# Attention in a transformer layer: dead corners of the early and late probability tiles share transposes, 9 per head in place of 12

## The diff under test

The key blocks are laid out in the order 3, 2, 1, 0, 4, 5, 6, 7, and the queries of the early tile with them. Then key block j of the early tile has live rows only up to (j + 1) * 32, and those rows are dead in block 5 + j of the late tile. For j = 0 to 2, three DMAs per head copy the live rows of the early tile over the dead rows of the late one; a transpose of such a block turns both. So the sets of transposes are three of three: late blocks 0 to 2; late 3, early 3, late 4; and the merged blocks. The third set waits for the copies and stands after the second half of the keys' projection. The late tile's scores, maximum and exponential now come first. The gather is cut in two: blocks 3 and 4 of both channel halves, then the others; each block has as many columns as before.

```diff
+BLOCKS = (3, 2, 1, 0, 4, 5, 6, 7)
+SLOTS, MERGED = 9, 3
-TURNS = ((0, 0), (1, 0), (1, GT))
+TURNS = (((1, 0), (1, 1), (1, 2)), ((1, 3), (0, 3), (1, 4)), ((1, 5), (1, 6), (1, 7)))
+TURN_SLOTS = (slice(0, 6, 2), slice(6, 9), slice(1, 6, 2))
+GATHER_FIRST, GATHER_REST = (3, 4), (0, 1, 2, 5, 6, 7)
...
+            def merge_tiles(h):
+                sp.wait_ge(exp_done, QT * (h + 1))
+                for g in range(MERGED):
+                    rows = slice(g * OWN_IN_BLOCK, (g + 1) * OWN_IN_BLOCK)
+                    sp.dma_start(prob_tile(1)[rows, (JB - MERGED + g) * P:N],
+                                 prob_tile(0)[rows, g * P:MERGED * P]).then_inc(merged, 16)
...
             for h in range(STEPS[0], HEADS):
...
+                if h + 2 >= HEADS:
+                    merge_tiles(h)
                 if h + 2 < HEADS:
                     for part in ("k0", "q", "k1"):
...
                             swap(swapped[:, g, c], turn[:, g, c, 1, :], k_swapped[g][c])
+                        if part == "k0" and h >= 0:
+                            merge_tiles(h)
...
             def turn_probs(h, i):
...
+                if i == 0:
+                    pe.wait_ge(exp_done, nth(h, 1))
+                    if h >= 1:
+                        pe.wait_ge(pt_lo, turn_count(h - 1, 2))
+                elif i == 1:
+                    pe.wait_ge(exp_done, QT * (h + 1))
+                    if h >= 1:
+                        pe.wait_ge(pt_lo, turn_count(h - 1, 1))
+                else:
+                    pe.wait_ge(merged, 16 * MERGED * (h + 1))
+                    pe.wait_ge(pt_lo, turn_count(h, 0))
...
             for h in range(HEADS - 2):
-                for t in range(h == 0, QT):
-                    score(h, t)
+                if h == 0:
+                    score(0, 1)
+                else:
+                    score(h, 1)
+                    score(h, 0)
...
                     turn_probs(h, 1)
-                    turn_probs(h, 2)
                     if pair_done:
                         queries(h + 2)
                     keys(h + 2, 1)
+                    turn_probs(h, 2)
                 else:
...
                     turn_probs(h, 1)
-                    turn_probs(h, 2)
                     if pair_done:
                         project(h - 2)
                     keys(h + 2, 1)
+                    turn_probs(h, 2)
                     for k in range(KC):
-                        gather(h // 2, k)
+                        gather(h // 2, k, GATHER_FIRST)
+                    for k in range(KC):
+                        gather(h // 2, k, GATHER_REST)
```

More of the change, by code:

```diff
@@ L30 @@
 PROB_AT = [0, TILE_KEYS[0]]
+BLOCKS = (3, 2, 1, 0, 4, 5, 6, 7)
+SLOTS, MERGED = 9, 3
+Q_AT = (P, 0)
 E, R = 6, 16
@@ L57, in work_order @@
     h = HEADS
-    uses += [("t2", h - 2), ("o", h - 4), ("o", h - 3), ("y", h - 4), ("y", h - 3), ("g0", h // 2 - 1), ("g1", h // 2 - 1)]
+    uses += [("o", h - 4), ("o", h - 3), ("y", h - 4), ("y", h - 3), ("g0", h // 2 - 1), ("g1", h // 2 - 1)]
     uses += [("o", h - 2), ("o", h - 1), ("bias", 0), ("y", h - 2), ("y", h - 1)]
@@ L84, in build @@
         rot_q = sb("rot_q", [P, 2, OWN])
-        mask = sb("mask_t", [P, N])
+        mask = sb("mask_t", [P, sum(TILE_KEYS)])
         turn = sb("turn", [P, 2, CHUNKS, 2, CH])
@@ L95, in build @@
         inv_sum = sb("inv_sum", [P, 4, QT])
-        pT_early = hi_lo("pT_early", [P, 2, GT, OWN])
-        pT_late = hi_lo("pT_late", [P, 2, GT, P])
+        pT = hi_lo("pT", [P, 2, SLOTS, P])
         gT = hi_lo("gT", [P, KC, 2, OWN])
@@ L154, in build @@
             "c_in", "ident_in", "tables_in", "late_table_in", "mask_in", "sum_in", "late_in"))
+        merged = sem("merged")
         wmod_in = [sem(f"wmod_in{n}") for n in range(3)]
@@ L200, in last_use, with turn_bank, nth @@
             return use[kind, h] - len(work) + 1
[L203 to L206, removed]
+        def turn_bank(i):
+            return turned[i % 2][:, 0:len(TURNS[i]) * P]
+        def nth(h, t):
+            return QT * h + (t if h == 0 else QT - 1 - t) + 1
         def turn_count(h, i):
@@ L211, in pt_place @@
         def pt_place(x, h, i):
-            t, j0 = TURNS[i]
-            return pT_late[x][:, h % 2] if j0 else pT_early[x][:, h % 2, :, t * P:(t + 1) * P]
+            return pT[x][:, h % 2, TURN_SLOTS[i], :]
         def prob_tile(t):
@@ L291, in _ @@
             sp.dma_start(rot_k[:, :, CH:N], rot_k_v[:, :, CH:N]).then_inc(late_table_in, 16)
-            sp.dma_start(mask[:, N - CH:N], dram["mask"]).then_inc(mask_in, 16)
+            sp.dma_start(mask[:, 0:CH], dram["mask_first"]).then_inc(mask_in, 16)
+            sp.dma_start(mask[:, N:N + CH], dram["mask_last"]).then_inc(mask_in, 16)
             sp.dma_start(bv[:, :], dram["L0_attn_bv"]).then_inc(mask_in, 16)
@@ L430, in score @@
                 if h >= 1:
-                    pe.wait_ge(max_done, QT * (h - 1) + t + 1)
-                    if t == 0 and h < HEADS - 1:
-                        pe.wait_ge(pt_lo, turn_count(h - 1, 2))
+                    pe.wait_ge(max_done, nth(h - 1, t))
                 else:
@@ L451, in turn_probs @@
             def turn_probs(h, i):
[L452 to L461, removed]
-                    pe.wait_ge(htok_ok, JB)
@@ L468, in turn_probs, with gather @@
+                if h == 0 and i < 2:
+                    pe.wait_ge(htok_ok, JB)
+                out_ps = turn_bank(i)
+                for n, (t, j) in enumerate(TURNS[i]):
+                    at = PROB_AT[t] + j * P
+                    mm = nc.tensor.transpose(out_ps[:, n * P:(n + 1) * P], probs[:, at:at + P], ident[:, :])
                 mm.then_inc(t_ready, 1)
-            def gather(p, k):
-                out_ps = claim(f"g{k}", p)[:, :].rearrange("p (e q) -> p e q", e=2)
+            def gather(p, k, blocks):
+                out_ps = claim(f"g{k}", p) if blocks is GATHER_FIRST else bank(f"g{k}", p)
+                out_ps = out_ps[:, :].rearrange("p (e q) -> p e q", e=2)
@@ L473, in gather @@
                 if p == 0:
                     pe.wait_ge(htok_ok, JB)
[L475 to L478, removed]
-                    for n, (x, z) in enumerate(PASSES):
-                        seen = pT_early[z][:, :, j, at:OWN] if j < GT else pT_late[z][:, :, j - GT, at - P:P]
-                        mm = nc.tensor.matmul(out_ps[:, :, at:OWN], h_tok[x][:, j, k * P:(k + 1) * P], seen,
-                                              start=j == 0 and n == 0, stop=j == JB - 1 and n == 2)
@@ L483, in gather @@
-                mm.then_inc(work_ready, 1)
+                pe.wait_ge(pt_lo, turn_count(2 * p + 1, 1 if blocks is GATHER_FIRST else 2))
+                for j in blocks:
+                    late = max(j - GT, 0) * OWN_IN_BLOCK
+                    to = P if j >= GT else P + (j + 1) * OWN_IN_BLOCK
+                    slot = 2 * j if j <= GT else 2 * (j - GT) - 1
+                    for n, (x, z) in enumerate(PASSES):
+                        seen = pT[z][:].rearrange("p e s q -> p e (s q)")[:, :, slot * P + late:slot * P + to]
+                        mm = nc.tensor.matmul(out_ps[:, :, late:to], h_tok[x][:, j, k * P:(k + 1) * P], seen,
+                                              start=j == GATHER_FIRST[0] and n == 0, stop=j == GATHER_REST[-1] and n == 2)
@@ L485, in values @@
+                if blocks is GATHER_REST:
+                    mm.then_inc(work_ready, 1)
             def values(h, chunks=range(KC)):
@@ L508, in project @@
                     for n, (x, z) in enumerate(PASSES):
-                        mm = nc.tensor.matmul(out_ps[:, t * DIM:(t + 1) * DIM], oT[x][:, e, t * P:(t + 1) * P],
+                        mm = nc.tensor.matmul(out_ps[:, t * DIM:(t + 1) * DIM], oT[x][:, e, Q_AT[t]:Q_AT[t] + P],
                                               weight_at("o", z, h, e, slice(0, DIM)), start=n == 0, stop=n == 2)
@@ L573, in _ @@
                     keys(h + 2, 1)
+                    turn_probs(h, 2)
                     for k in range(KC):
-                        gather(h // 2, k)
+                        gather(h // 2, k, GATHER_FIRST)
+                    for k in range(KC):
+                        gather(h // 2, k, GATHER_REST)
                         if (h, k) == (HEADS - 3, 0):
-                            for t in range(QT):
-                                score(h + 1, t)
+                            score(h + 1, 1)
+                            score(h + 1, 0)
             h = HEADS - 2
[L581 to L584, removed]
+            turn_probs(h, 0)
+            turn_probs(h, 1)
+            score(h + 1, 1)
+            score(h + 1, 0)
+            turn_probs(h, 2)
             values(h - 2)
             values(h - 1)
+            project(h - 2)
             turn_probs(h + 1, 0)
-            project(h - 2)
             turn_probs(h + 1, 1)
-            turn_probs(h + 1, 2)
             project(h - 1)
             for k in range(KC):
-                gather(h // 2, k)
```

(97 more changed lines are left out.)

## The computation

```python
# x: (2, 1024, 256); 16 heads of 128; h = layernorm(x) * (1 + ca) + sa
q = rotary(h @ Wq + bq) * 128 ** -0.5        # (2, 16, 1024, 128)
k = rotary(h @ Wk + bk)
v = h @ Wv + bv
sim = where(causal, -max, q @ k.T)           # key later than query: masked
out = softmax(sim) @ v
x = x + ga * (concat_heads(out) @ Wo + bo)
```

## Where the time went without the edit

| | |
|---|---|
| time, median of 3 runs | 246.62 us (245.89 to 246.79) |
| profiled execution (one of its own), span of its slowest core, core 4 | 253.6 us |
| its spans on cores 0 to 3 (granted clock) | 241.6, 238.8, 242.7, 242.2 us (0.985, 0.968, 0.977, 0.993) |
| its spans on cores 4 to 7 (granted clock) | 253.6, 251.4, 242.5, 244.6 us (0.866, 0.876, 0.979, 0.965) |
| busy on core 4: TensorE, VectorE, ScalarE, GpSimd | 95%, 76%, 53%, 62% |
| TensorE on core 2, 64 to 142 us | busy 78.00 of 78.00 us |
| all waits of TensorE on core 2 that the profile lists, longest source | 3.6 us, three times, scores for the low part of the queries |

### One profiled run, no edit

The page is one execution under the profiler, slowest core; times in us unless marked ns, Lnnn a source line. Parts: engine busy times, 40 slices in busy tenths (PEclk is TensorE's granted clock), DMA queues, the critical chain, the costliest instruction groups (busy, mean ns, idle before and its releaser), DMA issues. The chain is left out here.

```text
span 253.6 us, 4088 instructions; the slowest of 8 cores (238.8 to 253.6 us)
## 1 busy us (share of the span) xinstructions
PE 240.5 (95%) x1340; PEld 215.0 (85%) x1340; DVE 191.8 (76%) x342; ACT 135.5 (53%) x266; POOL 156.1 (62%) x139
## 2 busy tenths in 40 slices
PE   6799699999999999999999999999999999999984
PEld 4767587898999998999899889999899898888872
DVE  3585969899987488918994689948894996895474
ACT  5176666626563475427652756347544663872441
POOL 2050637698875766778558867796669846857200
PEclk9688888888888888888888888888899999999999
DMA  5998253760265314440454025321530154110001
GB/s 135 216 265 273 59 142 97 219 167 0 52 173 131 99 41 109 119 128 5 105 141 128 0 55 154 83 83 41 149 88 16 44 148 103 43 43 0 3 1 41
DMA packets 22213, 24.72 MB, mean 97 GB/s; under 512 B 3904, under 2 KB 16688, under 8 KB 22192
## 3 DMA queue, kind: packets, MB, share of 16 engines
q1 hardware_dynamic: 22048, 24.46, 36.4%
q10 hardware_dynamic: 144, 0.00, 0.0%
HBM read 13.70 MB, written 0.26 MB: 55 GB/s over the span
## 5 line engine op out<-in xcount | busy, mean ns | idle before, releaser
L249 POOL TENSOR_TENSOR turn<-turn,swapped 128x512 f32<-128x512 f32 x31 | 41.4, 1336 | 23.4 <-DMA swapped<-turn 23.3
L254 POOL TENSOR_TENSOR kT_lo<-turn,kT_hi 128x512 fp32r<-128x512 f32 x29 | 39.1, 1356 | 19.3 <-ACT kT_hi L691 19.1
L892 DVE SCALAR_TENSOR_TENSOR turn<-work,bk_t,rot_k 128x1024 f32<-128x1024 f32 x32 | 40.9, 1278 | 4.8 <-PE work L411 2.9
L679 ACT ACTIVATE probs<-probs,neg_max 128x512 f32<-128x512 f32 (+1 forms) x32 | 30.0, 938 | 21.9 <-DVE neg_max L882 21.3
L882 DVE CUSTOM_DVE_ANT_0 probs<-scores,mask_t 128x512 f32<-128x512 f32 (+1 forms) x32 | 30.3, 952 | 6.7 <-PE scores L447 6.6
L911 DVE TENSOR_TENSOR gT_lo<-work,gT_hi 128x512 fp32r<-128x512 f32 x15 | 10.3, 690 | 26.1 <-ACT gT_hi L701 26.1
L701 ACT ACTIVATE gT_hi<-work 128x512 fp32r<-128x512 f32 x15 | 9.0, 599 | 34.6 <-PE work L481 34.6
L684 ACT ACTIVATE pT_early_hi<-turned 128x512 fp32r<-128x512 f32 x32 | 19.0, 597 | 12.7 <-PE turned L465 12.6
L481 PE MATMUL work<-pT_early_hi,h_tok_hi 128*128 128x512 f32 (+1 forms) x64 | 24.6, 384 | 0.4 <-DVE pT_early_lo L906 0.4
L906 DVE TENSOR_TENSOR pT_early_lo<-turned,pT_early_hi 128x512 fp32r<-128x512 f32 x32 | 21.6, 684 | 3.0 <-ACT pT_early_hi L684 2.9
L481 PE MATMUL work<-pT_early_hi,h_tok_lo 128*128 128x512 f32 (+1 forms) x64 | 23.8, 373 | 0.0
(11 more groups left out here) (183 smaller groups left out, 657.4 us busy)
## 6 DMA issues: line engine op xcount, KB each, us to landing
swapped<-turn SPq DMA_DIRECT2D x64, 128.0 KB, 2.3
wk_raw<-in_L_attn_Wk SPq DMA_DIRECT2D x8, 256.0 KB, 2.9
wq_raw<-in_L_attn_Wq SPq DMA_DIRECT2D x8, 256.0 KB, 3.7
swapped_q<-turn_q SPq DMA_DIRECT2D x32, 64.0 KB, 2.0
wv_raw<-in_L_attn_Wv SPq DMA_DIRECT2D x8, 256.0 KB, 3.0
wo_raw<-in_L_attn_Wo SPq DMA_DIRECT2D x8, 256.0 KB, 3.3
swapped<-in_x SPq DMA_DIRECT2D x4, 256.0 KB, 5.5
wmod_late<-in_L_wmod SPq DMA_DIRECT2D x2, 512.0 KB, 9.7
```

The lines of the kernel that those rows point to most:

```text
L249: engine.tensor_tensor(k_turned(h % 2, c), k_turned(h % 2, c), swapped[:, h % 2, c, :], ALU.add).then_inc(k_added, 1)
L254: engine.tensor_tensor(kT[1][:, h % 2, at], k_turned(h % 2, c), kT[0][:, h % 2, at], ALU.subtract).then_inc(k_lo, 1)
L679: nc.scalar.activation(prob_tile(t), prob_tile(t), ACT.Exp, bias=neg_max[:, h % 2, t:t + 1], scale=-1.0, accum_out=row_sum[:, h % 2, t:t + ...
L892: nc.vector.scalar_tensor_tensor(out=turn[:, h % 2, c], in0=src, scalar=bk[:, h:h + 1], in1=rot_k[:, :, c * CH:(c + 1) * CH], op0=ALU.add, ...
```

## Forecast, written ahead of the run

TensorE was taken as the bound; 14 steps each losing about 1.8 to 2.2 us, net of saved transposes, add 25 to 30 us, a little less at both ends, with little counted for clock: 272 us, range 252 to 292 us.

## On the chip

The kernel now needs 23.3% more time.

The changed kernel took 305.33 us (median of all 4 runs, 302.95 to 309.08) against 246.70 us before (245.89 to 247.92): 1.2332 times as long, with an interval of 1.2251 to 1.2412. Ratios and intervals, and the times given for the experiments, are of runs in which neither die ran at a lower clock than the other; a median that takes in other runs is called one of all runs.

The account below looks back on a forecast made before the run.

Parts of the forecast that it names:

- 48 transposes less remove 4.2 us: On TensorE, the claimed bound: transposes take 0.088 us each, so 48 fewer remove 4.2 us.
- The copies, issued behind two swaps at 0.55 us each and landing after 2.0 us, cost a wait of 2.5 us in even and 2.0 us in odd steps: Before the third set of transposes: TensorE waits for the last copy, some 2.5 us in even steps, 2.0 us in odd.
- the way to a faster kernel: In the DMA queue: small copies issue and land far faster than swaps, giving 242.4 us; faster by over 0.5% had 0.09.
- A low clock after each wait might cost 20 us more; counted little: On TensorE after each step's wait: half clock doubles matmul times, another 20 us if every wait does it; little counted.
- the stretch quoted: Profile rows after idle time on this core: granted clock at 0.50 for two microseconds, matmuls taking twice as long.
- The gather keeps its column counts, and the narrower copies on ScalarE and VectorE are off the bound: In the gather and on ScalarE and VectorE: unchanged column counts and narrower copies off TensorE's bound; no cost given.
- A little less is lost at both ends, where no swap stands ahead: At the kernel's two ends: a little taken off the 25 to 30 us loss, as no swap precedes the copies there.
- one link: The serial chain through the DMA queue to the third set of transposes: 25 to 30 us net over 14 steps.

## Looking back

### Why the prediction was wrong

The main cause of the 58.6 us is the serial chain that the third set of transposes now hangs on, in two links. The first is the wait for the copies: with the copies written aside and not waited for, the kernel took 274.8 us in one run and 278.5 as the median of all five, so 27 to 31 us less. The second is the split of that set on VectorE, which the rest of the gather waits for and which stands behind a query split that is slow while GpSimd works: with the copies issued ahead of the swaps alone the kernel took 278.6 to 279.4 us, and with VectorE's split of the third set put ahead of the query split as well 262.0 and 265.0 us. The two repairs together take back 40 to 43 us. The links do not simply add, because in the changed kernel the first covers most of the second (on one core 5.7 us of waiting for the split; 17.0 us once the copies are not waited for).

- *48 transposes less remove 4.2 us.* Right: without the waits for the copies, even steps are 0.27 us shorter than before, 16 times that is 4.3 us.
- *The copies, issued behind two swaps at 0.55 us each and landing after 2.0 us, cost a wait of 2.5 us in even and 2.0 us in odd steps.* Right for the even steps: 2.4 to 2.5 us. In most odd steps it was 2.1 to 2.2 us, which is partly luck: the 2.0 us were not worked out, and in one such step TensorE, kept busy with five added matmuls and at full clock, filled and waited 3.3 us where it had waited 2.1. In all 31.6 us in 14 waits on the slowest core. The copies took 0.58 us each to issue and 1.8 us to land, hardly less than the swaps, so the way to a faster kernel, with copies that fit under the projections, was not open.
- *A low clock after each wait might cost 20 us more; counted little.* The 20 us do not follow from the stretch quoted: two microseconds at half clock lose one, which is 14 us for 14 waits. The clock did fall to 0.50, but after some of the waits only. With five matmuls put into each wait the mean clock rose from 0.915 to 0.965 on one core and the time fell by 6.0 us by the medians (2.5 by the ratios, whose intervals overlap), to 299.3, still above the range. So this did not carry the time out of it: a TensorE that is sooner done waits longer for the copies.
- *The gather keeps its column counts, and the narrower copies on ScalarE and VectorE are off the bound.* The column counts held, but that the copies are off the bound is the step that failed. Durations were compared, and not places: the split of the third set had stood ahead of the next queries, with the projections between it and the gather. Now it stands behind the projection of the keys, the key rotation and the query split, right ahead of its reader. A query split that takes 0.41 us at its shortest took 1.5 us in most odd steps and 7.8 us in one, while GpSimd was at work; before the change that one had cost the next scores 2.2 us, now it held the gather for 4.3 us, and up to 7.9 us where the copies were out of the way. With the copies ahead of the swaps, putting the split of the third set back ahead of the query split was worth 14 to 17 us.
- *A little less is lost at both ends, where no swap stands ahead.* Wrong by sign: from the fourteenth head's scores to the end core 2 took 65.5 us in place of 51.6. The trace lists new waits there (2.5 us for the low part of the queries, where it was 0.4; 2.6 us for that of the values; 1.2 us for the third split) and a stretch at half clock. With the copies ahead of the swaps and the third split ahead of the query split 11 us of this still stand, and turning the third set of the last head but one ahead of the last scores on top moved nothing (262.1 to 264.4 us): which order at the end costs what stays open.

So the forecast of 272 us was the sum of one link, rightly sized; the measured time has two links, a slower end and a few us of clock.

On the held-up split, the Trainium skill ("SBUF — State Buffer", section "SBUF: two separate sides") says that a VectorE instruction with two inputs in SBUF contends with a GpSimd instruction that reads SBUF, and that the loser blocks fully. The trace agrees in kind: both inputs of the query split lie in SBUF, and it ended 0.28 us after GpSimd's run of six instructions did (187.79 and 187.51 us). With the two splits exchanged the query split at the same place took 3.44 us, and again ended 0.29 us after a run of GpSimd, this time of three (157.38 and 157.09 us).

### What to carry to other kernels

When a piece of work gets a new input, follow it to its reader through every engine's own list: a small instruction moved behind an unsteady one takes over its worst case, even if nobody's work grew. A copy between two engines by DMA is priced by its place in the queue as much as by its size; put it ahead of transfers whose readers can wait, and take the waits apart one by one, because the longest hides the next.

### What the runs showed of the hardware that was not expected

- A VectorE instruction can last over a whole run of GpSimd instructions, and not over one of them only: 7.80 us for a split of 0.41 us, while GpSimd ran six in a row with no gap. It does not always: at 141.23 us on core 2 the same split took 1.49 us and ended 0.28 us after one GpSimd instruction (142.72 and 142.44 us), and the GpSimd instruction behind that one took 1.48 us in place of 1.28. What decides between the two is not shown.
- The clock does not fall after every wait of the same length: in odd steps on core 1, after a wait of 2.06 us that ended at 180.32 us the stretch 182 to 184 us stood at 0.50, and after a wait of 2.14 us that ended at 120.76 us all stretches up to 126 us stood at 1.00.
- On SyncE's queue the issue of a transfer took 0.58 us whether it moved 16 KB or 48 KB, and the landing hardly less (1.8 and 1.9 us). The Trainium skill ("DMA: Bandwidth & Descriptors", section "Issuing engines are not separate DMA queues") calls the time that an initiation takes on its sequencer usually small against the DMA itself; here it was a third of the landing, and not small: the four issues ahead of the last copy, two swaps and two copies, made 2.4 us of the chain that TensorE waited for (165.15 to 167.54 us on core 1).
